# Probabilities turned on TensorE instead of VectorE, contexts with 32-column weights, and scores issued ahead

### What does this kernel compute?

```python
x = _ln(src) * (1.0 + scale) + shift            # src (4, 1024, 512)
q = (x @ Wq + bq).reshape(B, S, 16, 32).transpose(0, 2, 1, 3)
k, v = ...                                      # likewise
scores = jnp.einsum('bhqd,bhkd->bhqk', q / math.sqrt(32), k) + attention_bias
scores = jnp.where(src_mask, -jnp.inf, scores)
probs = jax.nn.softmax(scores, axis=-1)
ctx = jnp.einsum('bhqk,bhkd->bhqd', probs, v).transpose(0, 2, 1, 3).reshape(B, S, 512)
x = x + (ctx @ Wo + bo)
h = _ln(x) * g2 + beta2
x = x + _gelu2(h @ W1 + b1) @ W2 + b2           # hidden width 2048
# then pairs of columns are rotated by theta and phi
```

### Which lines change?

Each row of probabilities is transposed on TensorE in eight 128x128 blocks, in two halves that each fill one PSUM bank; ScalarE copies the first half to SBUF and VectorE the second. The values stay in SBUF as the projection leaves them, with their bias added by VectorE, and the trip through HBM is gone. A context is now computed per unit of four heads and one tile of queries, with weights of 128 keys by 32 columns, four heads side by side; its two halves run in two successive slots. Reciprocal and product follow on VectorE per unit. A slot's order on TensorE is: transposes of one row of the slot before, first half of a projection, transposes of the other row, the next slot's scores, half a context, second half of the projection. 17 of the 32 slots have a projection. The core of the diff:

```diff
-PAIRS = ([(a, g, range(NT)) for a in range(NG - 1) for g in range(2)]
-         + [(NG - 1, g, tiles) for tiles in (range(2), range(2, NT)) for g in range(2)])
-SLOT_OF = [(n, t) for n, (_, _, tiles) in enumerate(PAIRS) for t in tiles]
-LAST_SLOT = [max(k for k, (n, _) in enumerate(SLOT_OF) if n == u) for u in range(len(PAIRS))]
-
-PARTS = [(a, range(NT)) for a in range(NG - 1)] + [(NG - 1, range(2)), (NG - 1, range(2, NT))]
-SLOT_PROJ = ([("v", 0, c) for c in range(NT)] + [("q", 1, 0), ("k", 1, 0), ("k", 1, 1), ("v", 1, 0)]
-             + [("q", 2, 0), ("k", 2, 0), ("k", 2, 1), ("v", 1, 1), ("v", 1, 2), ("v", 1, 3)]
-             + [("q", 3, 0), ("k", 3, 0), ("k", 3, 1)])
+SLOT_PROJ = ([("v", 0, c) for c in range(NT)] + [("q", 1, 0), ("k", 1, 0), ("k", 1, 1), ("q", 2, 0), ("k", 2, 0), ("k", 2, 1)]
+             + [("v", 1, c) for c in range(NT)] + [("q", 3, 0), ("k", 3, 0), ("k", 3, 1)])
 ALL_PROJ = START_PROJ + SLOT_PROJ
 
-
-MM_AT = {**{k: 16 for k in range(6)}, 8: 12, 11: 18, 12: 18, 15: 12, 16: 12, 19: 12, 20: 12, 23: 12}
-
-BURST_AT = {6: (0, 0, NB // 2), 7: (0, NB // 2, NB), **{LAST_SLOT[u] + 2: (u, 0, 18) for u in range(1, 6)},
-            **{LAST_SLOT[u] + 3: (u, 18, NB) for u in range(1, 6)}, 27: (6, 0, 20), 28: (6, 20, NB), 29: (7, 0, 12), 30: (7, 12, NB)}
-OUT_AT = {k: u for k, (u, _, hi) in BURST_AT.items() if hi == NB}
-
-LOAD_V_AT = {4: 0, 5: 1, 8: 2, 11: 3, 18: 4, 19: 5, 23: 6, 27: 7}
+PROJ_SLOTS = (0, 1, 2, 3, 4, 5, 6, 8, 9, 11, 12, 14, 16, 17, 19, 20, 22)
+
+CTX_AT = {4: (0, 0, NK), **{2 * u + 3: (u, 0, NK // 2) for u in range(1, UNITS)}, **{2 * u + 4: (u, NK // 2, NK) for u in range(1, UNITS)}}
...
-    vrep = [put(at_vrep + r * 8 * KB, f"vrep{r}", [P, NB, 2 * DH]) for r in range(2)]
-    vscr = nc.dram_tensor("vscr", [H // 2, DH, NB // NK, NK, 2 * DH], F32, kind="Internal").ap()
+    vst = put(at_vrep, "vst", [P, NK, D])
...
-    rb, rbT = put(at_rb, "rb", [P, NT, P]), put(at_rb + 2 * KB, "rbT", [P, NT, P])
-    pT = [put(at_pT + r * 32 * KB, f"pT{r}", [P, NT, 2, S]) for r in range(2)]
+    rb, rbT, bv = put(at_rb, "rb", [P, P]), put(at_rb + KB // 2, "rbT", [P, P]), put(at_rb + KB, "bv", [P, D])
+
+    pT = [put(at_pT + r * 16 * KB, f"pT{r}", [P, GH, NK, P]) for r in range(3)]
...
+    ps_pT, ps_ctx, ps_x = [ps_b[:, h, :] for h in range(2)], ps_b[:, 2, :], ps_b[:, 3, :]
+
+    ps_o, ps_y, ps_u = [ps_x, ps_x, ps_pT[0], ps_x], bank, [ps_pT[1], ps_ctx, ps_pT[0], ps_x]
...
+            def turn(s, half):
+
+                pe.wait_ge(exp_done, s + 1)
+                wait_if(pe, pT_out[half], s)
+                for i in range(NK // 2):
+                    kt = half * NK // 2 + i
+                    tr = pe.transpose(ps_pT[half][:, i * P:(i + 1) * P], row_at(s)[:, kt * P:(kt + 1) * P], ident[:])
+                tr.then_inc(pT_ready, 1)
+
             def turn_rb(n):
                 pe.wait_ge(rb_done, n + 1)
+                wait_if(pe, cn_done, n)
+                pe.transpose(ps_ctx[:, P:2 * P], rb[:], ident[:]).then_inc(rb_turned, 1)
+
+            def context(n, lo, hi):
+                a = n // NT
+                if lo == 0:
+                    for half in range(2):
+                        pe.wait_ge(pT_out[half], GH * (n + 1))
+                    pe.wait_ge(v_full, NT * (a // 2 + 1))
+                    wait_if(pe, cn_done, n)
+                for kt in range(lo, hi):
+                    for j in range(GH):
+                        mm = pe.matmul(ps_ctx[j * DH:(j + 1) * DH, 0:P], vst[:, kt, a * P + j * DH:a * P + (j + 1) * DH],
+                                       pT[n % 3][:, j, kt, :], start=(kt == 0), stop=(kt == NK - 1))
+                if hi == NK:
+                    mm.then_inc(pv_done, 1)
+
...
-            done = len(START_PROJ) * PROJ_MM
             for k in range(SLOTS):
-                if k in PART_AT:
-                    turn_rb(PART_AT[k])
-                if k in BURST_AT:
-                    context(*BURST_AT[k])
-                for i in range(MM_AT.get(k, 0)):
-                    n, m = divmod(done, PROJ_MM)
-                    if i == 0 and k - 1 in OUT_AT:
-                        pe.wait_ge(ctx_out, OUT_AT[k - 1] + 1)
-                    project(n, m, m + 1)
-                    done += 1
+                n = len(START_PROJ) + PROJ_SLOTS.index(k) if k in PROJ_SLOTS else None
+                if k:
+                    turn(2 * k - 2, 0)
+                    turn(2 * k - 2, 1)
+                if n is not None:
+                    project(n, 0, PROJ_MM // 2)
+                if k:
+                    turn(2 * k - 1, 0)
+                    turn(2 * k - 1, 1)
+                if k % 2 and k > 1:
+                    turn_rb(k // 2 - 1)
                 if k + 1 < SLOTS:
                     scores(k + 1)
-            context(8, 0, NB)
-            output(0)
-            turn_rb(len(PARTS) - 1)
-            context(9, 0, NB)
+                if k in CTX_AT:
+                    context(*CTX_AT[k])
+                if n is not None:
+                    project(n, PROJ_MM // 2, PROJ_MM)
+                if k == SLOTS - 2:
+                    output(0)
+            turn(STEPS - 2, 0)
+            turn(STEPS - 2, 1)
             output(1)
+            turn(STEPS - 1, 0)
+            turn(STEPS - 1, 1)
+            context(UNITS - 2, NK // 2, NK)
             turn_h(0)
+            turn_rb(UNITS - 1)
+            context(UNITS - 1, 0, NK)
...
-            def turn(s):
-
-                n, t = SLOT_OF[s // 2]
-                tiles = PAIRS[n][2]
-                dve.wait_ge(exp_done, s + 1)
-                if t == tiles[0] and s % 2 == 0:
-                    wait_if(dve, pv_done, n - 1)
-                dve.transpose(pT[n % 2][:, t - tiles[0], s % 2, :], row_at(s)[:]).then_inc(pT_done, 1)
-
-            def inverse(n):
-
-                tiles = PARTS[n][1]
+            def copy_turned(s, half):
+                un, j = divmod(s, GH)
+                dve.wait_ge(pT_ready, 2 * s + half + 1)
+                wait_if(dve, pv_done, un - 2)
+                dve.tensor_copy(pT[un % 3][:, j, half * NK // 2:(half + 1) * NK // 2, :], ps_pT[half].rearrange("p (k q) -> p k q", q=P)
+                                ).then_inc(pT_out[half], 1)
+
+            def add_bv(n):
+                what, h, c = ALL_PROJ[n]
+                dve.wait_ge(proj_mm, n + 1)
+                dve.wait_ge(bv_loaded, 16)
+                dve.tensor_tensor(vst[:, 2 * c:2 * c + 2, h * HALF:(h + 1) * HALF], ps_x.rearrange("p (t x) -> p t x", t=2),
+                                  bv[:, h * HALF:(h + 1) * HALF].unsqueeze(1).to_broadcast([P, 2, HALF]), ALU.add).then_inc(v_full, 1)
+
+            def finish_context(n):
+
+                a, t = divmod(n, NT)
                 dve.wait_ge(rb_turned, n + 1)
-                wait_if(dve, cn_scaled, n)
-                if n < len(PARTS) - 1:
-                    src = ps_b[:, RB_BANK[n], tiles[0] * P:(tiles[-1] + 1) * P].rearrange("p (t x) -> p t x", x=P)
-                else:
-                    src = ps_all[:, tiles[0]:tiles[-1] + 1, 0:P]
-                dve.reciprocal(rbT[:, tiles[0]:tiles[-1] + 1, :], src).then_inc(rbT_out, 1)
+                dve.wait_ge(pv_done, n + 1)
+                dve.reciprocal(rbT[:], ps_ctx[:, P:2 * P]).then_inc(rbT_out, 1)
+                dve.wait_ge(rbT_out, n + 1)
+                dve.tensor_tensor(cn[:, a, t * P:(t + 1) * P], ps_ctx[:, 0:P], rbT[:], ALU.mult).then_inc(cn_done, 1)
 
...
-                if k in PART_AT:
-                    inverse(PART_AT[k])
                 if k:
-                    turn(2 * k - 2)
-                    turn(2 * k - 1)
-                if k in OUT_AT:
-                    join_context(OUT_AT[k])
-            turn(STEPS - 2)
-            turn(STEPS - 1)
-            empty_rows()
-            low_context(0)
-            join_context(8)
-            residual(0)
-            inverse(len(PARTS) - 1)
-            low_context(1)
+                    copy_turned(2 * k - 2, 1)
+                    copy_turned(2 * k - 1, 1)
+                if k in PROJ_SLOTS:
+                    n = len(START_PROJ) + PROJ_SLOTS.index(k)
+                    if ALL_PROJ[n][0] == "v":
+                        add_bv(n)
+                if k in CTX_AT and CTX_AT[k][2] == NK:
+                    finish_context(CTX_AT[k][0])
+                if k == GSLOTS:
+                    empty_rows()
+                if k == SLOTS - 1:
+                    residual(0)
+            copy_turned(STEPS - 2, 1)
             normalise_h(0)
-            join_context(9)
+            copy_turned(STEPS - 1, 1)
             residual(1)
-            low_context(2)
+            finish_context(UNITS - 2)
             normalise_h(1)
-            low_context(3)
             low_h(0)
+            finish_context(UNITS - 1)
...
             for k in range(SLOTS):
+                if k:
+                    copy_turned(2 * k - 2, 0)
                 exp(2 * k)
                 exp(2 * k + 1)
-                if k + 1 in PART_AT:
```

(117 more changed lines are left out.)

159 lines of the change are left out of this document (51 added, 108 removed).

### Where does the old version spend its time?

One profiled execution on the slowest core, in us unless ns is written; L12 is line 12 of the kernel. 1 busy time (PEld: TensorE's weight loads), 2 busy tenths in 40 slices (PEclk: granted clock), 3 DMA queues, 4 the chain that ended last, 5 costly groups with the idle time before them and its releaser, 6 DMA issues.

```text
span 397.8 us, 8930 instructions; the slowest of 8 cores (390.2 to 397.8 us)
## 1 busy us (share of the span) xinstructions
PE 321.8 (81%) x3805; PEld 236.2 (59%) x3805; DVE 266.5 (67%) x408; ACT 195.9 (49%) x319; POOL 181.2 (46%) x101
## 2 busy tenths in 40 slices
PE   7685999286789987989866846786887999999992
PEld 7352976064447665655433443555766988888881
DVE  5787397817966698698679546793573455566447
ACT  3459678705635565258363424373364455444420
POOL 0058888899652299972972475331371000000000
PEclk9899899778787877778865866688999899999997
DMA  6998579799759563889793695312030033330002
GB/s 165 309 321 265 160 219 320 171 266 338 201 168 246 159 197 105 232 213 242 267 250 131 195 244 152 98 45 66 3 105 2 1 107 105 106 107 0 0 2 105
DMA packets 35351, 63.52 MB, mean 160 GB/s; under 512 B 3312, under 2 KB 21232, under 8 KB 34288
## 3 DMA queue, kind: packets, MB, share of 16 engines
q1 hardware_dynamic: 35312, 62.95, 54.7%
HBM read 59.79 MB, written 3.15 MB: 158 GB/s over the span
## 4 chain that ended last, share of the span: by engine, by line
PE 58%; issue 11%; DVE 11%; ACT 8%; DMA 6%; POOL 4%; SPq 3%; DVEq 0%; ACTq 0%; POOLq 0%
PE ps_b L570 18%; PE ps_s L664 12%; PE ps_b L673 11%; PE ps_s L539 5%; PE ps_b L509 5%; DMA wqk_raw<-in_Wq 3%; PE ps_b L515 3%; DVE rbT L834 2%; ACT row L1107 2%; DVE pT L823 2%; DVE row L813 2%; PE ps_s L588 2%; ACT cn L1078 2%; DMA vrep<-vscr 2%; DMA vscr<-vout 1%
## 5 line engine op out<-in xcount | busy, mean ns | idle before, releaser
L470 POOL TENSOR_TENSOR row<-row,maskneg 128x1024 f32<-128x1024 f32 x64 | 135.6, 2148 | 28.2 <-DMA row<-in_bias 28.2
L1107 ACT ACTIVATE row<-row,negmax 128x1024 f32<-128x1024 f32 x64 | 73.4, 1148 | 101.5 <-DVE negmax L813 101.4
L813 DVE CUSTOM_DVE_ANT_0 row<-ps_s,row 128x1024 f32<-128x1024 f32 x64 | 75.8, 1220 | 56.3 <-PE ps_s L539 52.7
L570 PE MATMUL ps_b<-pT,vrep 32*64 32x256 f32 (+1 forms) x2560 | 82.5, 412 | 35.9 <-issue 15.3
L570 PEld LDWEIGHTS ps_b<-pT,vrep 32*64 32x64 f32 x2560 | 60.8, 164 | 66.3 <-issue 41.4
L823 DVE STREAM_TRANSPOSE pT<-row 128x1024 f32<-128x1024 f32 x64 | 75.4, 1217 | 0.0
L664 PE MATMUL ps_s<-hT,w_part 128*128 128x512 f32 (+1 forms) x240 | 48.5, 356 | 3.3 <-DVE hT L899 3.3
L539 PE MATMUL ps_s<-kpair,qpair 32*128 32x512 f32 x256 | 45.0, 761 | 6.5 <-DVE negmax L813 3.2
L664 PEld LDWEIGHTS ps_s<-hT,w_part 128*128 128x128 f32 x240 | 40.3, 198 | 9.6 <-DVE hT L899 3.1
L673 PE MATMUL ps_b<-w_part,u 128*128 128x512 f32 x192 | 45.9, 389 | 0.0
L673 PEld LDWEIGHTS ps_b<-w_part,u 128*128 128x128 f32 x192 | 35.9, 188 | 7.4
(11 more groups left out here) (136 smaller groups left out, 382.2 us busy)
## 6 DMA issues: line engine op xcount, KB each, us to landing
row<-in_bias SPq DMA_DIRECT2D x64, 512.0 KB, 7.1
vrep<-vscr SPq DMA_DIRECT2D x32, 256.0 KB, 8.3
w_raw<-in_W SPq DMA_DIRECT2D x32, 256.0 KB, 3.0
xin<-in_x SPq DMA_DIRECT2D x4, 512.0 KB, 8.0
ada<-in_W_ada SPq DMA_DIRECT2D x4, 512.0 KB, 11.7
vscr<-vout SPq DMA_DIRECT2D x32, 64.0 KB, 5.6
wqk_raw<-in_Wq SPq DMA_DIRECT2D x4, 256.0 KB, 13.6
wqk_raw<-in_Wk SPq DMA_DIRECT2D x4, 256.0 KB, 10.8
```

Of the source, the lines that this page charges most:

```text
L470: pool.tensor_tensor(row_at(s)[:], row_at(s)[:], maskneg[:, t, :], ALU.add).then_inc(mask_added, 1)
L570: mm = pe.matmul(ps_b[b % 2 * 2 * DH:(b % 2 + 1) * 2 * DH, quad, 0:cols], vrep[n % 2][quad * DH:(quad + 1) * DH, b % GH * NK + b // GH, :] ...
L813: dve.tensor_tensor_reduce(row_at(s)[:], ps_s[s % 2][:], row_at(s)[:], -1.0, 3.0e38, ALU.add, ALU.min, negmax_at(s)).then_inc(max_done, 1)
L1107: act.activation(row_at(s)[:], row_at(s)[:], ACT.Exp, scale=-1.0, bias=negmax_at(s), accum_out=sums_at(s)).then_inc(exp_done, 1)
```

### How fast was the old version?

| what | value |
|---|---|
| time, median of 3 runs | 400.58 us (400.06 to 401.03) |
| the profiled execution | 399.61 us, span of the slowest core 397.8 us |
| busy: TensorE, VectorE, ScalarE, GpSimd | 321.8, 266.5, 195.9, 181.2 us |
| context matmuls (L570), 2560 | 82.5 us |
| score matmuls (L539), 256 | 45.0 us |
| VectorE transposes of rows (L823), 64 | 75.4 us, 1217 ns each |
| exponentials on ScalarE (L1107), 64 | 73.4 us |
| mask added to bias on GpSimd (L470), 64 | 135.6 us |
| DMA traffic of the core | 63.52 MB |

### Faster or slower?

Change in run time: +3.3%.

The changed kernel takes 414.5 us (median of 4 runs, 413.6 to 420.2) where the kernel before takes 400.8 in the same comparison: a ratio of 1.033, with a 95% interval of 1.025 to 1.040. The forecast was 422 us, with a range of 397 to 442. Some executions, such as the one of 420.2 us, have one die at a lower granted clock; they are left out of the ratio and of the times of the first three experiments, for which one of three, one of four and four of ten executions then remain.

The account below looks back on a forecast made before the run. The prediction took TensorE to set the pace where the change acts. Slots of 211 us against 179 gave +32, VectorE's waits +14, give-back -11, the stage behind -13: net +22, or 422 us, range 397 to 442.

Parts of the forecast that it names:

- That TensorE's work sets the length of the slots: In the 17 slots with a projection, TensorE's scores, transposes, half context and projection add up to 133 us.
- the chain of scores, two maxima, a copy, four transposes and scores: In the 15 slots without a projection this round takes 5.4 us, against 4.6 of TensorE work: 81 us.
- The base of the comparison: The slots, less 3 us for the first ones, take 211 us where 179 go now: 32 us more.
- The clock of 0.81: TensorE's work in the slots runs at granted clock 0.81: four transposes 0.56 us, half a context 1.1.
- the way to 388 us: Other side: full clock, VectorE's waits hidden behind projections, slots about 180 us, tail saves 13; chance of faster 0.19.
- VectorE's waits in its order: VectorE waits for a context or values' projection before the next scores; half the slots stretch 1 to 2 us, 14 in all.
- The give-back of 11 us for pauses and for gaps counted twice: In the slots, pauses in which the clock fell and gaps counted twice give back 11 us.
- The 13 us from the stage behind the slots: Of the 40 us between slots and dense hidden layer, short last contexts and narrow reciprocals save about 13.

Follow-up runs that it names:

- the first three experiments: Changed kernel with a quarter of the transposes: 409.6 us; with reciprocal and product one slot later: 404.4; with the values' bias later too: 398.6 to 400.2.

### Why the prediction came near, and which of its steps failed

**The main cause.** The changed kernel is slower, 414.5 us against 400.8, because TensorE issues the next slot's scores (the product of queries and keys from which VectorE takes row maxima) ahead of half a context and of half a projection, while VectorE's own order still puts the end of that work (reciprocal and product of a context, bias of the values) ahead of the maxima of those scores. With the scores put back behind both and everything else of the change left in, the kernel took 397.3 us, a ratio to the kernel before of 0.999 (0.991 to 1.007) instead of 1.033 (1.025 to 1.040). With the scores left in front and VectorE's reciprocal, product and three of the bias additions moved one slot later it took 398.6 to 400.2 us, a ratio of 1.003. Two different repairs of the same disagreement each take the whole loss away. Everything else of the change together (transposes on TensorE, narrow contexts, values kept in SBUF) leaves the time where it was; no run takes these apart.

Most of the loss hangs on the half projection: with the scores put behind the half context alone the kernel still took 409.8 us, a ratio of 1.027. The two repairs also work in different places. The scores put last shortened slots 0 to 11 by 4.9 us and slots 12 to 18 by 6.8, and left slots 23 to 30, which have no projection, as they were. VectorE's work moved later left slots 0 to 11 as they were, and shortened slots 12 to 18 by 9.2 and slots 23 to 30 by 7.5. Some 4 of the 4.9 us lie in slots 4 to 11, where the projections are of queries and keys, which ScalarE takes and not VectorE; why the scores last help there stays open.

**That TensorE's work sets the length of the slots: failed.** The forecast added up the work of each slot and let TensorE set the pace in the 17 slots with a projection. With TensorE's work unchanged and VectorE's moved later, the slots took 219.1 us instead of 236.3. With three of four transposes left out, the kernel still took 409.6 us: TensorE was busy 20.6 us less in the slots, they were 2.2 us shorter, and its idle time rose from 42.8 to 61.1 us. For the 15 slots without a projection the forecast took the chain of scores, two maxima, a copy, four transposes and scores as 5.4 us; the parts that it names add up to 4.9, counting the scores once. The eight such slots at the end took 6.6 us each, and 5.7 once the reciprocal and product no longer stood in the chain.

**The base of the comparison: failed.** The forecast set 211 us for 32 slots against 179 us before, and booked 32 us more. But the 179 us were a window from 78 to 257 us, which holds 192 of the 256 score matmuls, those of 24 slots; the first scores of the kernel before start at 36.5 us, and its slots take 223.5 us. Against that base the same 211 us would have been 12.5 us less. The changed kernel's slots took 236.3.

**The clock of 0.81: failed.** It was taken over from the kernel before, where in the profiled execution the clock of each of the eight cores stayed at 0.81 or below for 100 us or more. In the changed kernel no core has such a stretch; the slots ran at a mean of 0.92, mostly at full speed (2.4 GHz), with 31 to 37 us per core at half speed (1.2 GHz), estimated from the granted clock. Eight transposes back to back took 0.87 us, so four 0.44 rather than 0.56, half a context 1.01 rather than 1.1. The forecast had this as the way to 388 us, with slots of 180: the clock nearly came, the short slots did not. The Trainium skill, TensorE: Matmul & The Clock Gate, Part 1, describes a peak-current limiter that takes a die to 13/16 of the clock when three or more of its cores run dense matmuls; 13/16 is 0.81, and the level agrees with the trace. It does not agree that the dense load alone decides: the feed-forward part, dense on all eight cores, ran at 0.98 to 0.99 on each of them in the changed kernel.

**VectorE's waits in its order: the right mechanism, near in size.** The forecast gave 14 us for VectorE standing before the end of a context or of a projection of values ahead of the next scores. Undoing the order gave back 17 us in all, 13 to 15 of them in the slots. The trace of the changed kernel shows 17.5 us of VectorE idle before the reciprocals and 25.8 before the bias additions; with the scores last these are 5.5 and 14.5. The forecast named the scores that wait, but booked the wait as one addition among several, where undoing the order took the whole loss away. The reverse was expected even after the trace was known (15 to 30 us more with the scores last), and that was wrong too.

**The give-back of 11 us for pauses and for gaps counted twice: not found.** No run shows such a term. TensorE idles 42.8 us in the slots after 47.5 before, and the slots as a whole came out longer than forecast.

**The 13 us from the stage behind the slots: failed.** It took 46.9 us before and 47.2 after. The contexts there are short now, 5.2 us of TensorE instead of 10.3. But the low part of the context, which the output projection needs (a float32 value goes in as a high and a low part), moved from VectorE to GpSimd, behind the low part of the hidden weights. The chain of the changed kernel that ended last has this twice, before each of the last two output projections (start us, us, engine, tile, line):

```profile
284.55 0.96 ACT w_part L1000
285.58 2.34 POOL w_part L411
287.92 1.23 POOL cT L390
289.29 4.33 PE ps_b L511 x12
...
303.76 1.06 ACT w_part L1000
304.88 2.35 POOL w_part L411
307.24 1.24 POOL cT L390
308.61 5.46 PE ps_b L511 x12
```

That these 7.2 us of GpSimd, and the lower clock behind them (0.65 and 0.50 in the two output projections), hold up what the short contexts save is read from the chain; no run tried another order.

That the sum came within 8 us is luck, for its errors cancel: 44 us too much from the short base, against a sum for the slots that was 22 us too low (214 with the 14 and the 11, measured 236) and 13 us behind the slots that did not come.

### What carries over to other kernels?

When one engine's instructions are moved forward, look at the queue of the engine that takes their results: if its order still waits first for what they were moved ahead of, the early result lies idle and the round gets longer. In this kernel moving both orders or neither took the loss away, and the two ways helped in different slots: the scores put back gained where projections stood, and the reciprocal moved later gained 7.6 us where none stood and the scores put back gained nothing. Before a stage is compared with its forecast, cut it at the events, first and last instruction of the loop, and count the repetitions in it.

### What did the runs show of the hardware that was not expected?

- Leaving work out lowered the clock: with three of four transposes gone the slots ran at 0.82 instead of 0.92, with an estimated 55 to 85 us per core at half speed instead of 31 to 37. With VectorE's reciprocal, product and three bias additions moved later they ran at 0.98, and the same work took 183.1 us of busy TensorE instead of 193.5. The Trainium skill, TensorE: Matmul & The Clock Gate, Part 1, says that an idle array falls to half rate and is released by activity; the traces agree in part: in the changed kernel the clock was 0.50 from 182 to 184 us, behind a pause of 1.97 us that ended at 180.1, but stayed at 1.00 behind one of 1.93 us that ended at 189.9.
- In the profiled execution of the kernel before, the clock of all eight cores did not rise above 0.81 for 100 us or more, with pieces at half speed in between: from 90 to 104 us on six of them and from 160 us on two, through sparse and dense work alike. It was so on two cores with contexts of half the width, and on none with the new contexts, in six kernels.
- Contexts with 32 columns of weights, four heads side by side, overlap well: 32 instructions of 128 columns took 1.01 us at full clock, 32 ns each, where each of eight transposes back to back, also of 128 columns, took 109 ns.
